# Splitting the value products of an attention step in two, with maxima and a score between the parts

## The diff under test

TensorE's order in a step becomes: score 3 of the step before, score 0, first maxima, (turn), score 1, value products of the step before for the first 256 of each 512 queries, second maxima, score 2, value products for the other 256, extra tile. The number of value matmuls doubles, each with half the columns; ring places, ScalarE's extra tile (now ahead of exp 3), its copy for the turn (after exp 0) and its copy of PV (after exp 3 of the pair's first step) follow the new order.

```
 def score_at(p, s, j):
 
-    turns = min(p, ALL_PAIRS - 1) + (p < ALL_PAIRS - 1 and s >= turn_step(p))
-    return 1 + TILES * 4 * p + 4 * s + j + turns + extras_before(p, s)
+    turns = min(p, ALL_PAIRS - 1) + (p < ALL_PAIRS - 1 and (s, j) > (turn_step(p), 0))
+    return 1 + TILES * 4 * p + 4 * s + j + turns + extras_before(p, s) + (j == 3 and (p, s) in EXTRA)
 
 
 def turn_at(p):
 
-    return score_at(p - 1, turn_step(p - 1), 0) - 1 if p else 0
+    return score_at(p - 1, turn_step(p - 1), 0) + 1 if p else 0
 
 
 def extra_place(p, s):
-    return score_at(p, s, 3) + 1
+    return score_at(p, s, 2) + 1
 
 
 
@@ -457,53 +457,64 @@
                 nc.tensor.transpose(bank(place)[0:4 * TILES].bitcast(BF16)[:, 0:128], NS[:, p % 2, :], IDB[:, :])\
                   .then_inc(ring_full, 1)
 
-            def scores(p, s, half):
+            def scores(p, s, j):
 
                 i = p % BUFS
-                if s == 0 and half == 0:
+                if s == 0 and j == 0:
                     if p == 0:
                         pe.wait_ge(ld_parts[0], 128)
                     pe.wait_ge(ld_shift[i], 64 * (p // BUFS + 1))
-                for hh in range(2):
-                    place = score_at(p, s, 2 * half + hh)
-                    rows = slice(64 * hh, 64 * hh + CROWS + 2)
-                    wait_bank(place)
-                    nc.tensor.matmul(bank(place), KD[rows, i, hh, s * 128:(s + 1) * 128],
-                                     QD[rows, i, hh, half * HALF:(half + 1) * HALF],
-                                     start=True, stop=True).then_inc(ring_full, 1)
-
-            def values(p, s):
+                half, hh = j // 2, j % 2
+                place = score_at(p, s, j)
+                rows = slice(64 * hh, 64 * hh + CROWS + 2)
+                wait_bank(place)
+                nc.tensor.matmul(bank(place), KD[rows, i, hh, s * 128:(s + 1) * 128],
+                                 QD[rows, i, hh, half * HALF:(half + 1) * HALF],
+                                 start=True, stop=True).then_inc(ring_full, 1)
+
+            def values(p, s, quarter):
 
                 step = TILES * p + s
-                if s == 0:
+                if s == 0 and quarter == 0:
                     if p % PAIRS == 0:
                         pe.wait_ge(v_ready, 2 * (p // PAIRS + 1))
                     wait(pe, evac, p)
                 pe.wait_ge(exp_done, 4 * step + 4)
+                here = slice(quarter * HALF // 2, (quarter + 1) * HALF // 2)
                 for j in range(4):
                     half, hh = j // 2, j % 2
                     g = 2 * hh + half
                     v = (hh * TILES + s) * VROW
-                    last = nc.tensor.matmul(PV[32 * g:32 * g + VROW, :], VA[:, p, v:v + VROW],
-                                            PT[:, step % PT_STEPS, j, :], start=(s == 0), stop=(s == TILES - 1))
-                last.then_inc(pv_done, 1)
+                    last = nc.tensor.matmul(PV[32 * g:32 * g + VROW, here], VA[:, p, v:v + VROW],
+                                            PT[:, step % PT_STEPS, j, here], start=(s == 0 and quarter == 0),
+                                            stop=(s == TILES - 1 and quarter == 1))
+                if quarter == 1:
+                    last.then_inc(pv_done, 1)
 
             def pair(p):
                 for s in range(TILES):
-                    if s == turn_step(p) and p + 1 < ALL_PAIRS:
-                        turn(p + 1)
+
+                    if s > 0:
+                        scores(p, s - 1, 3)
+                    elif p > 0:
+                        scores(p - 1, TILES - 1, 3)
                     scores(p, s, 0)
                     units = [(p + ahead, qt, hh) for ahead, qt in due(p, s) for hh in range(2)
                              if p + ahead < ALL_PAIRS]
                     for unit in units[:1]:
                         maximum(*unit)
+                    if s == turn_step(p) and p + 1 < ALL_PAIRS:
+                        turn(p + 1)
                     scores(p, s, 1)
-                    for unit in units[1:]:
-                        maximum(*unit)
-                    if s > 0:
-                        values(p, s - 1)
-                    elif p > 0:
-                        values(p - 1, TILES - 1)
+                    for quarter in range(2):
+                        if s > 0:
+                            values(p, s - 1, quarter)
+                        elif p > 0:
+                            values(p - 1, TILES - 1, quarter)
+                        if quarter == 0:
+                            for unit in units[1:]:
+                                maximum(*unit)
+                            scores(p, s, 2)
                     if (p, s) in EXTRA:
                         kind, g, n = EXTRA[p, s]
                         wait_bank(extra_place(p, s))
@@ -583,13 +594,15 @@
             pe.wait_ge(pv_zero, 1)
             for p in range(ALL_PAIRS):
                 pair(p)
+            scores(ALL_PAIRS - 1, TILES - 1, 3)
 
             pe.wait_ge(mx_taken, 2 * TILES * ALL_PAIRS)
             pe.wait_ge(z_taken, 3)
             for n in range(3):
                 tile("z", 1, n, last_bank[n]).then_inc(z_ready, 1)
                 if n == 0:
-                    values(ALL_PAIRS - 1, TILES - 1)
+                    for quarter in range(2):
+                        values(ALL_PAIRS - 1, TILES - 1, quarter)
 
             pe.wait_ge(wl_loaded, 64)
             pe.wait_ge(wl_sums, 1)
@@ -605,22 +618,22 @@
         def _(act):
             def pair(p):
                 for s in range(TILES):
-                    if s == turn_step(p) and p + 1 < ALL_PAIRS:
-                        take_turn(p + 1)
                     step = TILES * p + s
                     for j in range(4):
+                        if j == 3 and (p, s) in EXTRA:
+                            kind, g, n = EXTRA[p, s]
+                            if kind in ("t", "q", "k", "n"):
+                                act.wait_ge(ring_full, extra_place(p, s) + 1)
+                                act_extra(kind, g, n, bank(extra_place(p, s)))
                         place = score_at(p, s, j)
                         act.wait_ge(ring_full, place + 1)
                         if j == 0:
                             wait(act, pv_done, step - PT_STEPS + 1)
                         nc.scalar.activation(PT[:, step % PT_STEPS, j, :], bank(place), ACT.Exp).then_inc(exp_done, 1)
-                        if s == 1 and j == 1 and p:
-                            copy_out(p - 1)
-                    if (p, s) in EXTRA:
-                        kind, g, n = EXTRA[p, s]
-                        if kind in ("t", "q", "k", "n"):
-                            act.wait_ge(ring_full, extra_place(p, s) + 1)
-                            act_extra(kind, g, n, bank(extra_place(p, s)))
+                        if j == 0 and s == turn_step(p) and p + 1 < ALL_PAIRS:
+                            take_turn(p + 1)
+                    if s == 0 and p:
+                        copy_out(p - 1)
                     if later(p, s, -2) in EXTRA:
                         kind, g, n = EXTRA[later(p, s, -2)]
                         if kind == "z" and n == 2:
```

## The program it belongs to

```
q, k, v = heads(layernorm(x) @ W.T + b)          # (2, 16, 1024, 8)
w = softmax(einsum('bhsd,bhzd->bhsz', q, k))      # 2 layers x 32 heads x 1024 x 1024
x = x + project(einsum('bhsz,bhzd->bhsd', w, v))  # layer 2: times a gate per token
```

## The kernel as it stood

| | |
|---|---|
| median of 3 runs | 806.38 us (803.5 to 809.91) |
| profiled execution | 803.37 us, span 801.5 us |
| PE busy | 677.4 us (85%) |
| DVE busy | 670.4 us (84%) |
| ACT busy | 589.1 us (73%) |
| POOL busy | 149.7 us (19%) |
| chain that ended last, by line | value products 29%, scores 20%, exp 17%, maxima 7%, reductions 6% |

### One profiled run, no edit

The page is one execution under the profiler, slowest core; times in us unless marked ns, Lnnn a source line. Parts: engine busy times, 40 slices in busy tenths (PEclk is TensorE's granted clock), DMA queues, the critical chain, the costliest instruction groups (busy, mean ns, idle before and its releaser), DMA issues.

```text
span 801.5 us, 12003 instructions
## 1 busy us (share of the span) xinstructions
PE 677.4 (85%) x4400; PEld 155.5 (19%) x4400; DVE 670.4 (84%) x796; ACT 589.1 (73%) x1156; POOL 149.7 (19%) x122
## 2 busy tenths in 40 slices
PE   4579888888888889888888888888888888888873
PEld 2121111111111222211111222221111111111212
DVE  2888899898989866898899876888888989889466
ACT  4456778888888676688888666678888888888780
POOL 3373000000001228390000133744000010000000
PEclk9577999999999999999999999999999999999998
DMA  3525111111113001132112211015111311110020
GB/s 96 184 75 186 43 44 45 44 44 45 44 44 99 26 25 44 41 132 99 39 34 70 67 44 40 5 56 190 44 45 45 102 45 41 43 40 11 5 76 27
DMA packets 29068, 48.74 MB, mean 61 GB/s; under 512 B 5973, under 2 KB 10101, under 8 KB 29009
## 3 DMA queue, kind: packets, MB, share of 16 engines
q1 hardware_dynamic: 25088, 34.92, 14.1%
q0 software_dynamic: 3920, 13.04, 4.7%
HBM read 31.38 MB, written 16.11 MB: 59 GB/s over the span
## 4 chain that ended last, share of the span: by engine, by line
PE 62%; ACT 18%; DVE 11%; issue 6%; POOL 2%; DMA 1%; DVEq 0%; ACTq 0%; POOLq 0%
PE PV L487 29%; PE RG L471 20%; ACT PT L616 17%; PE MX L422 7%; DVE NM L741 6%; ACT E L642 2%; PE RG L525 2%; PE RG L522 1%; DVE stats L824 1%; PE RG L530 1%; DVE VA L798 1%; POOL ONN L1084 1%; DMA X<-x 1%; PE RG L543 1%; DVE Z L962 1%
## 5 line engine op out<-in xcount | busy, mean ns | idle before, releaser
L741 DVE TENSOR_REDUCE NM<-MX 128x1 f32<-128x1024 f32 x512 | 602.6, 1219 | 83.1 <-PE MX L422 82.1
L616 ACT ACTIVATE PT<-RG 128x512 f32<-128x512 f32 x1024 | 533.6, 603 | 135.2 <-PE RG L471 133.6
L471 PE MATMUL RG<-QD,KD 50*128 50x512 bf16 x1024 | 292.9, 389 | 70.0 <-ACT PT L616 58.7
L487 PE MATMUL PV<-PT,VA 128*9 128x512 f32 x2048 | 271.2, 602 | 11.5 <-ACT E L642 10.3
L422 PE MATMUL MX<-KD,QD 48*128 48x512 bf16 x992 | 243.5, 386 | 4.3 <-DVE NM L741 4.1
L471 PEld LDWEIGHTS RG<-QD,KD 50*128 50x128 bf16 x1024 | 72.4, 93 | 419.0 <-ACT PT L616 322.6
L1071 POOL DMA_DIRECT2D ON<-head_sums x6 | 3.3, 550 | 311.7 <-DMA head_sums<-E 174.3
L487 PEld LDWEIGHTS PV<-PT,VA 128*9 128x9 f32 x2048 | 30.5, 88 | 120.1 <-ACT PT L616 90.2
L422 PEld LDWEIGHTS MX<-KD,QD 48*128 48x128 bf16 x992 | 51.1, 95 | 10.1 <-DVE NM L741 9.8
L1020 POOL TENSOR_TENSOR RN<-N,half_neg 128x64 f32<-128x64 f32 x4 | 42.2, 10560 | 35.3 <-ACT N L664 35.3
L642 ACT COPY E<-PV 128x512 f32<-128x512 f32 x32 | 19.0, 593 | 1.9 <-PE PV L487 1.9
(11 more groups left out here) (129 smaller groups left out, 264.8 us busy)
## 6 DMA issues: line engine op xcount, KB each, us to landing
QD<-q_parts SPq DMA_DIRECT2D x128, 96.0 KB
KD<-k_parts SPq DMA_DIRECT2D x128, 96.0 KB
q_parts<-QB POOLq DMA_DIRECT2D x9, 256.0 KB, 2.9
q_parts<-QB POOLq DMA_DIRECT2D x3, 768.0 KB, 4.6
k_parts<-KB POOLq DMA_DIRECT2D x9, 256.0 KB, 5.0
k_parts<-KB POOLq DMA_DIRECT2D x3, 768.0 KB, 7.5
head_sums<-E SPq DMA_DIRECT2D x124, 18.0 KB
QD<-NB SPq DMA_DIRECT2D x128, 2.0 KB
```

Source lines behind the costliest of these rows:

```text
L471: nc.tensor.matmul(bank(place), KD[rows, i, hh, s * 128:(s + 1) * 128], QD[rows, i, hh, half * HALF:(half + 1) * HALF], start=True, stop=T ...
L487: last = nc.tensor.matmul(PV[32 * g:32 * g + VROW, :], VA[:, p, v:v + VROW], PT[:, step % PT_STEPS, j, :], start=(s == 0), stop=(s == TILE ...
L616: nc.scalar.activation(PT[:, step % PT_STEPS, j, :], bank(place), ACT.Exp).then_inc(exp_done, 1)
L741: nc.vector.tensor_reduce(NM[:, pm % 2, c:c + 1], MX[:, hh, :], AX.X, ALU.max, negate=True)\
```

## Forecast, written ahead of the run

The prediction took a loop of waits through ScalarE and TensorE as the bound, no engine being full: 2.59 us becomes 2.74, so 227 plain steps times 0.15 add 34 us. Predicted: 840 us, 8 times in 10 between 812 and 862.

## On the chip

The kernel now needs 6.2% more time.

The changed kernel took 857.16 us (median of 4 runs, 849.33 to 860.69) against 805.95 us for the kernel before (median of 4, 803.5 to 809.91). The ratio of the means of the runs is 1.0617, with a 95% interval of 1.0526 to 1.0708, so 6.2% slower.

A forecast was written before the change was run, and what follows sets the result against it.

The forecast's parts named there:

- a longer loop: In a plain step, the new loop from exp 3 to exp 3 takes 2.74 us, 0.15 more than before.
- The price of a part: In the value products, each part pays about 0.08 us of start-up and drain again, so takes 0.57.
- The strongest way to the other side: Parts drain under following maxima and scores: 0.43 each, loop 2.46, 30 us back, 777 us; faster by over 1%: 0.08.
- The turn: In the step with the turn, the new order loses or gains a few hundredths of a us.
- The copy of PV: Once per pair, the copy of PV waits about as long in the new loop as in the old.
- the extra tiles: The 29 steps with an extra tile wait about as long in the new loop as in the old.

## Review

### Why the prediction was right, and where its sum was short

The prediction was slower, 840 us (812 to 862). The measured 857.16 us lies in its range, 17 us above its point. The way and the mechanism were right; that the time still fell inside owes something to the width of the range, since of the 51 us between the medians the loop gives 31, and most of the rest came from terms that the sum had put at nothing or at a few hundredths: the turns, the clock, the steps with extra tiles and the start.

**The main cause, a longer loop, was right, and its size nearly so.** In the kernel before, no engine is full in a plain step; a loop of waits sets its length: exp 0, score 3, second maxima, value products, score 0, exp 0, 2.59 us. The changed order replaces it by exp 3, first value part, second maxima, score 2, second value part, score 3, exp 3. Its trace shows 0.65 + 0.55 + 0.23 + 0.31 + 0.55 + 0.42 = 2.71 us. The same sum gave the measured step of other orders: with the maxima moved ahead of the first part 2.49 us (expected 2.48), 2.37 us with the products undivided behind score 2 (expected 2.36), and 2.76 us with them undivided ahead of the maxima (expected 2.79). The prediction had 2.74 for this loop, 0.15 over before, and counted 227 steps, +34 us. Measured, 255 steps times 0.12 is 31 us of the 57 between the spans of the two profiled runs (801.5 and 858.8 us). The changed kernel's profiled run is the slowest of its four, so the 57 hold some 6 us more than the difference of the medians.

**What made this order lose is what stands between exp 3 and the next exp 3.** The turned order with undivided products behind the maxima and score 2 took 766.34 us, 5% less than before. There the second maxima run before exp 3 is done and only one passage through score 2 remains. The change puts the first part (the products for half the queries) ahead of them, so that 0.55 for it and 0.23 for the maxima lie in the loop, 0.78 in place of nothing, while the second part is only 0.43 shorter than the whole products (0.55 against 0.98): 0.35 a step more than that order, as the steps show within rounding (2.71 less 2.37).

**The price of a part was nearly right, and its reason now has a run.** The prediction took 0.57 for each part, from an estimate of 0.08 over half of 0.98; it was 0.55, 0.06 over half. Two parts directly behind each other in the old order took 0.98 together, the time of the undivided products, and that kernel 807.67 us, 1.0009 of before. So it is neither the instructions nor the split itself that costs, but a passage between value products and matmuls of another shape: 2 x 0.55 less 0.98 is 0.12 for leaving the products once more. Entering them costs too: from a score or the maxima to the next such matmul it is 0.22, to the products 0.31, 0.09 more. A further part so takes 0.21 of TensorE's time; the loop pays 0.12 of it, because the first part's entry falls into the wait for exp 3.

The Trainium skill says in "TensorEngine Tiling (Array Packing)", section Key Properties, that changing the tiling mode drains TensorE. The trace agrees. Value products (128 rows by column groups of nine) and scores (50 rows) differ in tiling mode, but also in type, f32 and bf16; the turn, the transpose that runs once per pair, tells the two apart. It is bf16 like the scores, but 128 rows by 32 columns, like the products, each of which writes its nine columns into a group of 32. In the kernel before it follows the products (start us, busy us):

```profile
645.84 1.05 PE L487 MATMUL PV<-PT,VA 128*9 128x512 f32 x8
...
646.71 0.22 PE L457 MATMUL RG<-IDB,NS 128*32 128x128 bf16 x1
...
646.86 0.39 PE L471 MATMUL RG<-QD,KD 50*128 50x512 bf16 x2
```

In all 31 such steps the turn starts 0.86 to 0.87 us after the products, where a score starts after 0.98: without a change of shape the 0.12 is gone. The strongest way to the other side, parts of 0.43 that drain under what follows, did not occur: each took 0.55.

**The turn was mis-sized.** The prediction let the step with the turn lose or gain a few hundredths. A turn step takes 0.32 us over a plain one, 0.03 before. The turn's ring place puts score 1 behind exp 3 of the step before, and with it the first part: score 1 at 651.80, 0.65 after exp 3, the part at 652.12. 31 turns times 0.29 is 9 us. With the maxima moved ahead of the first part as well, this queue behind exp 3 was forecast at 0.5 and measured at 0.54.

**The clock was left out of the sum.** The granted clock averaged 0.946 of full in the changed kernel's profiled run, 0.968 before. Half speed (1.2 in place of 2.4 GHz) had 53 us of the steps in place of 19. The stretch from 106.6 us on is one of them; from 100 to 106 us TensorE was busy 4.64 of 6 us at full clock, and just ahead of the fall it stood idle for 1.01 us, waiting for VectorE's reductions. Windows of the changed kernel (length, then PE, PEld, DVE, ACT, POOL busy, PEclk, DMA share, GB/s) and, below, that idle time and two value parts a step apart:

```profile
100.00:106.00 6.00, 4.64 (x42) 1.05 (x38) 5.29 (x7) 3.97 (x8) 0.00 (x0) 1.00 0.02 3
106.60:123.70 17.10, 16.79 (x98) 2.52 (x95) 10.53 (x9) 9.18 (x17) 0.00 (x0) 0.50 0.16 48
...
106.34 0.40 PE L422 MATMUL MX<-KD,QD 48*128 48x512 bf16 x2 [1.01 <-DVE NM L754]
...
109.45 1.04 PE L488 MATMUL PV<-PT,VA 128*9 128x256 f32 x8
...
113.75 1.04 PE L488 MATMUL PV<-PT,VA 128*9 128x256 f32 x8
```

A step at half speed is 4.30 us, 1.59 more than at full. The 17 steps that touch half speed in either run took 15.7 us more than before, of which their share of the 0.12 is 2; 2.3 us more passed before the first exp, where the old order with the products split and nothing else changed, whose time was that of before, also had 2.4 more. Loop 31, turns 9, half speed about 14 and the start 2 make 56 of the 57 us; the last one is what small differences in single steps leave. The four runs of the changed kernel bear the clock out: their spans were 858.8, 858.0, 852.6 and 847.5 us at mean clocks of 0.946, 0.943, 0.955 and 0.961. Why the clock fell more often was not tried.

**The copy of PV was right, the extra tiles nearly.** The prediction let the 29 steps with an extra tile, and the copy of PV once per pair, wait about as long as before. The two steps beside a copy grew by 0.14 us each on average, little over a plain step's 0.12, so the copy itself added next to nothing. The steps with an extra tile, left out of the 227, grew all the same: by 0.30 us on average in the 22 that ran at full clock in both kernels (0.25 in those without a turn), some 9 us for 29, of which the loop's and the turns' sums above hold more than half.

### What to carry to other kernels

When no engine is full, follow one step's loop of waits and write down what stands on it in order; moving work only helps if it leaves the stretch between the last exp and the next wait for it. Here undivided products at the end of that stretch gave 2.37 us a step, while parts around maxima and a score gave 2.71. Where matmuls of one shape stand together, splitting them was free; each further switch to another shape and back cost TensorE 0.21 us, 0.12 of it on the loop. And check ring places: an item inserted into a ring shifts by one what the following items wait for.

### What the runs showed of the hardware that was not expected

- Sixteen matmul records of value products with 256 queries took the same 0.98 us as eight with 512, so halving the columns cost nothing as long as no other shape stood between.
- The price of leaving the products hardly depends on the clock. At half speed a part took 0.97 us (median of 15 in the changed kernel) and the undivided products 1.83 (two in the kernel before), so 2 x 0.97 less 1.83 is again about 0.12.
- TensorE's clock fell to half for 17.1 us in the middle of the changed kernel's steps (from 106.6 us on), while the kernel before had 1.00 in the same stretch (106 to 124 us). The profiled runs of before, the changed kernel and the four experiments had mean clocks from 0.946 to 0.968. The steps touched by half speed took 15.7 us more than before in the changed kernel and 9.3 in the one with the maxima ahead, 1 to 2% of the time.
